# Two graph layers in one pipelined kernel: another order of the engines' work

**Profiler page.** How to read it: one execution, slowest core, us unless ns; L and a number is a source line. 1 busy time by engine, 2 the same in 40 slices (tenths; PEclk the granted TensorE clock), 3 DMA queues, 4 the chain that set the end, 5 groups by cost and what they waited for, 6 DMA issues and landing times.

```text
span 1468.6 us, 45667 instructions
## 1 busy us (share of the span) xinstructions
PE 1288.1 (88%) x16832; PEld 947.2 (64%) x16832; DVE 1096.5 (75%) x2405; ACT 811.0 (55%) x1885; POOL 912.4 (62%) x1145
## 2 busy tenths in 40 slices
PE   4699998888998888898888898888899888899874
PEld 3566666666676666676666676666666666667642
DVE  5777777778777778777777877777877777877753
ACT  4555556555556555645655655655555655555532
POOL 3556666666666666666666666666666666666554
PEclk9899999999999999999999999999999999999987
DMA  7221122221122222112222112222112222111210
GB/s 223 63 63 55 32 70 71 61 71 54 36 64 71 62 70 67 40 46 71 71 61 71 43 39 71 71 61 71 54 31 69 71 61 71 54 38 54 59 35 33
DMA packets 174966, 91.12 MB, mean 62 GB/s; under 512 B 138064, under 2 KB 166608, under 8 KB 174928
## 3 DMA queue, kind: packets, MB, share of 16 engines
q1 hardware_dynamic: 174928, 90.60, 21.4%
HBM read 40.25 MB, written 12.58 MB: 36 GB/s over the span
## 4 chain that ended last, share of the span: by engine, by line
PE 23%; issue 22%; DVE 19%; POOL 13%; ACT 10%; DMA 6%; SPq 5%; DVEq 1%; POOLq 0%; ACTq 0%
PE bank L414 9%; PE bank L465 7%; DMA qx_both<-q_both 5%; ACT px_hi L704 4%; POOL x_res L869 4%; SPq L317 4%; PE bank L386 4%; POOL ea L784 4%; DVE stats L898 3%; PE bank L401 3%; DVE c_E L978 2%; POOL d_half_E L804 2%; DVE q_both L1001 2%; DVE stats_F L898 2%; DVE stats_E L898 2%
## 5 line engine op out<-in xcount | busy, mean ns | idle before, releaser
L414 PE MATMUL bank<-w_hi,hT_E 128*64 128x384 f16 x1536 | 210.3, 343 | 1.2 <-DVE hT_E L909 0.9
L465 PE MATMUL bank<-k_hi,qx_both 128*128 128x64 f16 x1536 | 101.4, 218 | 114.2 <-DMA qx_both<-q_both 114.2
L414 PE MATMUL bank<-w_hi,hT_F 128*64 128x384 f16 x1536 | 200.2, 329 | 0.0
L376 PE MATMUL bank<-hT_A,w_hi 128*128 128x256 f16 x1152 | 193.1, 275 | 0.0
L804 POOL TENSOR_TENSOR d_half_E<-d_full,d_half_E 128x384 f16<-128x384 f32 x128 | 115.5, 916 | 109.7 <-ACT d_half_E L592 109.7
L969 DVE TENSOR_TENSOR d_full<-bank,bias_rows 128x384 f32<-128x384 f32 x256 | 136.5, 553 | 60.2 <-PE bank L414 59.4
L465 PEld LDWEIGHTS bank<-k_hi,qx_both 128*128 128x128 f16 x1536 | 97.0, 115 | 121.8 <-issue 110.1
L1068 DVE TENSOR_TENSOR px_lo<-bank,px_hi 64x384 f16<-64x384 f32 x256 | 142.2, 555 | 36.4 <-ACT px_hi L704 29.4
L631 ACT ACTIVATE s<-s 128x768 f32<-128x768 f32 x64 | 53.8, 843 | 202.8 <-POOL s L811 202.8
L376 PE MATMUL bank<-hT_A,w_lo 128*128 128x256 f16 x576 | 158.7, 275 | 7.2 <-POOL hT_A L855 7.2
L804 POOL TENSOR_TENSOR d_half_F<-d_full,d_half_F 128x384 f16<-128x384 f32 x128 | 114.7, 917 | 70.3 <-ACT d_half_F L592 70.3
(11 more groups left out here) (141 smaller groups left out, 3787.4 us busy)
## 6 DMA issues: line engine op xcount, KB each, us to landing
x_ln<-x SPq DMA_DIRECT2D x32, 384.0 KB, 3.1
x_res<-x SPq DMA_DIRECT2D x32, 384.0 KB, 3.2
qx_both<-q_both SPq DMA_DIRECT2D x128, 96.0 KB, 2.3
x_mid<-x_res SPq DMA_DIRECT2D x32, 384.0 KB, 2.7
x_old<-x_mid SPq DMA_DIRECT2D x32, 384.0 KB, 2.9
out<-c_F SPq DMA_DIRECT2D x32, 384.0 KB, 2.5
adj<-adj SPq DMA_DIRECT2D x64, 64.0 KB, 2.7
adjs<-adj SPq DMA_DIRECT2D x31, 128.0 KB, 3.1
```

Of the source, the lines that this page charges most:

```text
L376: last = nc.tensor.matmul(out_ap, wh[:, w, c, m * P:(m + 1) * P], h_[:, c, hh, node0:node0 + nodes], start=(n == 0), stop=(n == 3 * C - 1))
L414: last = nc.tensor.matmul(out[side * N:(side + 1) * N, 0:D], h_[:, c, hh, at], wh[:, wround(r, which), c, :], start=(n == 0), stop=(n == 3 ...
L465: last = nc.tensor.matmul(dst, qx[qh][:, c * UG + graph, slot:slot + 2, :].rearrange("p h q -> p (h q)"), k_half[kh][:, c, graph * N:(grap ...
```

**Starting point.**

| | before |
|---|---|
| time, median of 3 | 1467.26 us (1465.34 to 1470.32) |
| the profiled execution: its time, its span | 1470.29 us, 1468.6 us |
| TensorE matmuls busy | 1288.1 us (88%) |
| VectorE busy | 1096.5 us (75%) |
| GpSimd busy | 912.4 us (62%) |
| ScalarE busy | 811.0 us (55%) |
| chain that ended last: DMA of q / its issue on the queue | 5% / 4% |

**Reference program.**

```python
h = relu(layernorm(x))
q, k, v = (split_heads(h @ W + b) for W, b in ((Wq, bq), (Wk, bk), (Wv, bv)))
scores = einsum('bhqd,bhkd->bhqk', q, k) / sqrt(32) + beta * adj
probs = softmax(where(adj > 0, scores, -9e15))
x = x + merge_heads(einsum('bhqk,bhkd->bhqd', probs, v))

h = relu(layernorm(x))
for wl, bl, ws, bs, wr, br, g, b in two_rounds:          # "E", then "F"
    a = softmax(einsum('bid,bjd->bij', h, h) / sqrt(384))
    delta = a * adj
    attn = delta / (sum(delta, -1) + 1e-10)
    ctx = (attn * upper) @ (h @ wl.T + bl) + diag(attn) * (h @ ws.T + bs) + (attn * lower) @ (h @ wr.T + br)
    h = relu(layernorm(ctx) * g + b)
x = x + h
```

**Change tried.** Six reorderings; no operation is added or taken away.

- TensorE: the transposes of E's input come ahead of v (they were behind it), and E's projections for tile 0 ahead of the scores (they were behind them, ahead of the similarities).
- PSUM banks: `FILLS` follows that order.
- ScalarE: the last ReLU of the output unit moves behind F's turned input; the high half of E's turned input comes ahead of v's; E's projection halves come ahead of the exponentials.
- VectorE: the three groups of low halves of q and k come first, then the low half of E's turned input, and then the last layer norm, the mask and v's low half, which were mixed with them; E's projection sums come ahead of the score sums.
- GpSimd: the residual of the output unit moves behind the low half of F's turned input; E's low projection halves ahead of the subtraction of the maxima.

```diff
 FILLS = (
-    [("QK", k) for k in range(3)] + [("V", 0), ("V", 1), ("TE", 0), ("TE", 1), ("TF", 0), ("TF", 1)]
-    + [("S", k) for k in range(4)] + [("DE", k) for k in range(3)] + [("U", 0)] + [("DF", k) for k in range(6)]
+    [("QK", k) for k in range(3)] + [("TE", 0), ("TE", 1), ("V", 0), ("V", 1), ("TF", 0), ("TF", 1)]
+    + [("DE", k) for k in range(3)] + [("S", k) for k in range(4)] + [("U", 0)] + [("DF", k) for k in range(6)]
...
@@ TensorE
+                if live(uE):
+                    pe.wait_ge(sem["z1"], due("z1", uE))
+                    transposes(i, "TE", "E", z1, uE)
                 if live(u0):
                     for t in range(T):
                         wait_bank(pe, i, "V", t)
                         dense(ps("V", t)[:, 0:D], WV, hT["A"], t).then_inc(filled["V"], 1)
-                if live(uE):
-                    pe.wait_ge(sem["z1"], due("z1", uE))
-                    transposes(i, "TE", "E", z1, uE)
                 if live(uF):
                     pe.wait_ge(sem["zE"], due("zE", uF))
                     transposes(i, "TF", "F", c_s["E"], uF)
-                if live(u0):
-                    scores(i, u0)
                 if live(uE):
...
                     pe.wait_ge(sem["tE_lo"], due("tE_lo", uE))
                     pe.nop(nofuse=True)
                     weigh(i, "DE", "E", 0, 0)
+                if live(u0):
+                    scores(i, u0)
...
@@ ScalarE
                 if live(uF):
                     norm_apply("E", uF, c_s["E"], c_s["E"], "zE")
-                if live(uO):
-                    act.wait_ge(sem["yb"], due("yb", uO))
-                    nc.scalar.activation(c_s["F"][:, :, :], c_s["F"][:, :, :], ACT.Relu).then_inc(sem["clipped"], 1)
                 if live(u0):
                     query_key_hi(u0, 2)
+                if live(uE):
+                    relu_hi("TE", "E", uE, "tE_hi")
+                if live(u0):
                     for t in range(T):
                         act.wait_ge(filled["V"], nth("V", u0, t))
...
-                if live(uE):
-                    relu_hi("TE", "E", uE, "tE_hi")
...
+                if live(uO):
+                    act.wait_ge(sem["yb"], due("yb", uO))
+                    nc.scalar.activation(c_s["F"][:, :, :], c_s["F"][:, :, :], ACT.Relu).then_inc(sem["clipped"], 1)
+                if live(uE):
+                    weigh_hi("E", uE, 0)
                 if live(u0):
                     exp_scores(u0, 0)
-                if live(uE):
-                    weigh_hi("E", uE, 0)
...
@@ GpSimd
+                if joint_live(v):
+                    side_adjacency(v)
+                if live(uF):
+                    for c in range(C):
...
+                                                hT["F"][:, c, 0, :], ALU.subtract).then_inc(sem["tF_lo"], 1)
                 if live(uO):
                     pool.wait_ge(sem["x1_moved"], due("x1_moved", uO))
                     pool.wait_ge(sem["clipped"], due("clipped", uO))
...
-                if joint_live(v):
-                    side_adjacency(v)
-                if live(uF):
-                    for c in range(C):
...
+                if live(uE):
+                    weigh_lo("E", uE, 0)
                 if live(u0):
                     subtract_max(u0, 0)
-                if live(uE):
-                    weigh_lo("E", uE, 0)
-                if live(u0):
                     subtract_max(u0, 1)
...
@@ VectorE
                 if live(u0):
                     query_key_lo(u0, 0)
+                if live(u0):
+                    query_key_lo(u0, 1)
+                    query_key_lo(u0, 2)
+                if live(uE):
+                    relu_lo("TE", "E", uE, "tE_hi", "tE_lo")
                 if live(uO):
                     dve.wait_ge(sem["rstdF"], due("rstdF", uO))
...
                 if live(u0):
-                    query_key_lo(u0, 1)
-
                     dve.wait_ge(sem["adj0_in"], due("adj0_in", u0))
...
-                    query_key_lo(u0, 2)
...
-                if live(uE):
-                    relu_lo("TE", "E", uE, "tE_hi", "tE_lo")
+                if is_first(uE):
+                    dve.wait_ge(bias_scaled, 1)
+                if live(uE):
+                    weigh_full("DE", "E", 0, uE, 0)
                 if live(u0):
                     dve.wait_ge(sem["madd"], due("madd", u0))
                     score_sums(u0, 0)
                     score_sums(u0, 1)
-                if is_first(uE):
-                    dve.wait_ge(bias_scaled, 1)
-                if live(uE):
-                    weigh_full("DE", "E", 0, uE, 0)
```

More of the change, by code:

```diff
@@ L815, in body @@
                 u0, uE, uF, uO, v = i, i - 1, i - 2, i - 3, i - 1
[L816 to L820, removed]
                 if joint_live(v):
@@ L828, in body @@
                                                 hT["F"][:, c, 0, :], ALU.subtract).then_inc(sem["tF_lo"], 1)
+                if live(uO):
+                    pool.wait_ge(sem["x1_moved"], due("x1_moved", uO))
+                    pool.wait_ge(sem["clipped"], due("clipped", uO))
+                    nc.gpsimd.tensor_tensor(c_s["F"][:, :, :], c_s["F"][:, :, :], x1_old[:, :, :], ALU.add)\
+                        .then_inc(sem["out_ready"], 1)
                 if is_first(uE):
@@ L832, in body @@
                         .then_inc(bias_scaled, 1)
-                if live(u0):
-                    subtract_max(u0, 0)
                 if live(uE):
@@ L837, in body @@
                 if live(u0):
+                    subtract_max(u0, 0)
                     subtract_max(u0, 1)
```

**Estimate beforehand.** TensorE was taken to bound the kernel. Replacing a 3.57 us wait by about 1.4 us saves 2.2 us in each of 31 to 32 iterations, about 69 us: 1398 us, range 1372 to 1432 us.

**Effect.** The edit saved 3.0% of the run time.

| | before | after |
|---|---|---|
| time, median of 4 | 1466.3 us (1464.82 to 1470.32) | 1422.3 us (1421.15 to 1424.29) |
| the profiled execution: its time, its span | 1470.29 us, 1468.6 us | 1421.67 us, 1420.0 us |
| mean granted TensorE clock | 0.951 | 0.982 |
| TensorE matmuls busy | 1288.1 us | 1267.3 us |
| VectorE busy | 1096.5 us | 1134.4 us |

The ratio is 0.9697, with a 95% interval of 0.9674 to 0.972: 44.0 us faster.

What follows compares the result with a forecast made beforehand.

Steps and rivals of the forecast that it cites:

- the shorter waits: TensorE, each iteration: 3.57 us of waiting for q replaced by about 1.4 us, 2.2 us saved, about 69 us in all.
- The copy of q would land under the projections: TensorE before the scores: tile 0's stacked matmuls, 3.05 us, cover q's spread copy, so the 3.57 us wait goes.
- A new wait of about 1.4 us: TensorE after the transposes, done 708.23 us: waits for the first layer's turned input's low half, done 709.43 us; 1.4 with signalling.
- the later stages follow TensorE and open no second wait: Stages after TensorE's new wait: assumed no further wait; half the saving lost to new waits downstream would give 1432 us.
- The feared other side: Turned input's low half comes late behind ScalarE and VectorE; TensorE waits over 4 us, about 1482 us; chance of slower 0.05.

**Why the prediction was right, and where its sum was not.**

**The main cause of the measured outcome.** The kernel became 44.0 us faster mainly because TensorE's clock stopped falling. Before, TensorE stood idle for 3.8 us in each iteration, waiting for the copy of q; after most of these waits its granted clock was 0.50 (1.2 GHz) for a stretch, and such an iteration took 43.9 to 44.7 us instead of 42.40. With 18 useless matmuls laid into that wait, and every order as before, the clock's mean rose from 0.951 to 0.981, the iterations took 42.4 us each, and the kernel ended at 1437.3 us beside 1471.2: 33.9 us without any earlier score. The change breaks the one wait into four of 0.26 to 1.08 us, after none of which the clock falls (1.00 between 100 and 1340 us). The other 10 us or so go with an iteration that is 0.27 us shorter at the full clock, 42.13 us instead of 42.40. A sum by the mean clock alone would put the whole gain down to it: 0.982 over 1420.0 us against 0.951 over 1468.6 us is 26 us lost instead of 72 us, if each microsecond counts with the share of the clock that it lacked. That sum counts too much, as for the filled wait it gives 45 us where 33.9 us were measured. The Trainium skill, on the page "TensorE: Matmul & The Clock Gate", section "HAM oscillation — how this bites in real kernels", describes this pattern, bursts of matmuls with waits between them that bring the throttle back in each round. The trace of the kernel before agrees for most rounds, with 0.50 after the wait that ended at 667.33 us, but not for each: after a wait of the same length, at 712.06 us, the clock stayed at 1.00. What decides between the two no run here shows.

**The direction and the range held; the sum did not.** 69 us were predicted, 1398 us, and 44.0 us came. That the time lies in the range of 1372 to 1432 us is luck: the shorter waits, the only gain that the prediction counted, gave about 9 us (0.27 us in each of 32 iterations), which alone would have left the kernel at about 1458 us, an estimate. The clock, which it did not count, gave the rest. Point by point:

- The copy of q would land under the projections and the old wait go: right, 1.0 us instead of 114.2 us.
- A new wait of about 1.4 us for the low half of the turned input: right in place and cause, 1.08 us.
- "I take it that the later stages follow TensorE and open no second wait": this is the step that failed. Three more waits opened, 0.93, 0.65 and 0.26 us, and with the first they make 2.92 us against 3.84 us. TensorE is also 0.53 us longer busy in an iteration at the full clock with the same matmuls (39.09 us of 42.13, before 38.56 of 42.40). Part of that are the transposes of the next input, 34.4 us in all instead of 27.8: their weight loads stop midway for VectorE's projection sums, 10.4 us in 28 waits, a fifth wait that does not show as idle time of the matmuls. So an iteration without a drop of the clock became only 0.27 us shorter, 9 us in 32, where 2.2 us had been put down.
- The clock stood in no term of the sum. It gave what the waits did not.

**Why the later stages did not follow.** After the change the iteration is a loop through VectorE, GpSimd and ScalarE, with TensorE waiting for it. The score sums stand on VectorE behind the last layer norm, the mask and v's low half; from there the way goes over the similarity maxima, the next norm's statistics, GpSimd, the attention on ScalarE and the halves of the probabilities to the low projection halves on which TensorE waits. And it goes on, to the statistics behind the attention, the first layer's norm, the last halves of k and the low half of the turned input, with which it began 42.13 us earlier. These lines of the changed kernel's timeline (start us, us, engine: DVE is VectorE, ACT ScalarE, POOL GpSimd) show where it passes from engine to engine, up to TensorE's wait that ends at 770.66 us:

```profile
744.78 0.95 DVE L928 TENSOR_REDUCE side_sum<-ea 128x12 f32<-128x768 f32 x1 [1.96 <-POOL ea L785]
746.80 1.28 ACT L614 ACTIVATE attn<-ea,rden 128x128 f32<-128x128 f32 x4 [2.49 <-issue]
...
754.92 0.69 DVE L945 TENSOR_TENSOR aT<-bank,aT 128x512 f16<-128x512 f32 x1 [0.46 <-ACT aT L626]
756.11 0.98 ACT L592 CAST d_half_E<-d_full 128x384 f16<-128x384 f32 x2 [1.22 <-DVE d_full L969]
756.69 1.78 POOL L805 TENSOR_TENSOR d_half_E<-d_full,d_half_E 128x384 f16<-128x384 f32 x2 [0.97 <-ACT d_half_E L592]
760.42 0.56 DVE L898 BATCH_NORM_STATS2 stats<-x_res 128x6 f32<-128x384 f32 x1 [0.39 <-POOL x_res L869]
765.08 0.22 POOL L764 TENSOR_SCALAR ve_E<-mv_E 128x2 f32<-128x2 f32 x1 [1.12 <-DVE mv_E L902]
766.45 1.31 ACT L574 ACTIVATE c_E<-c_E,shift_E,rstd_E 128x384 f32<-128x384 f32 x2 [1.43 <-POOL shift_E L775]
768.51 0.88 DVE L1001 SCALAR_TENSOR_TENSOR k_lo<-bank,param_cols,k_hi 128x256 f16<-128x256 f32 x2 [1.62 <-ACT k_hi L639]
```

Between these lines the engine that the way runs on stands idle for no more than 0.1 us at a time, and at none of them does it wait for TensorE. (The attention starts when VectorE's reciprocal has ended, at 746.72 us.)

VectorE has got longer on this way without any new operation: it is busy for 1134.4 us instead of 1096.5. The mean of the scaling of the similarity maxima, 128x4 values, went from 0.36 to 1.18 us, that of the last step of the last layer norm from 0.61 to 1.00 us, that of the first step of the mask from 0.38 to 0.73 us (its second step went from 0.60 to 0.49). That this loop sets the time was tried on the smallest of them: with the scaling on ScalarE the iteration went from 42.13 to 41.38 us and the kernel to 1399.0 us, 0.950 of the kernel before instead of 0.970, and TensorE's matmuls were the same. From the other side, with TensorE's new order alone and the other engines as before, the kernel took 1602.8 us in one run, as VectorE then stood 6.9 us in each iteration before its first score sum. Without the other engines' new order the kernel loses 9 per cent.

The scaling lasted until GpSimd's subtraction beside it ended, 740.06 against 740.04 us in the iteration shown, and it did so before the change too, where it only began later in the subtraction (timeline of the kernel before):

```profile
719.61 1.48 POOL L811 TENSOR_TENSOR s<-s,s_max 128x768 f32<-128x768 f32 x1
...
720.71 0.41 DVE L921 TENSOR_SCALAR u_nmax<-u_max 128x4 f32<-128x4 f32 x1
```

In the changed kernel it begins 0.28 to 0.29 us behind the subtraction's start in each iteration of the steady part and takes 1.21 us; before the change it began 1.03 to 1.15 us behind and took 0.35 to 0.47 us. In either kernel it ends 0.02 to 0.03 us behind the subtraction. Once, near the end of the changed kernel, nothing runs on GpSimd beside it, and it takes 0.17 us. The Trainium skill, on the page "SBUF — State Buffer", section "SBUF: two separate sides", says that VectorE and GpSimd share a pair of ports under an exclusive lock, so that of a GpSimd operation and a VectorE operation that needs the pair (one in a two-port mode, or one with two inputs in SBUF) the later stands still until the other is done. The ends of these two agree with that. The two other lengthened steps now run beside GpSimd's low halves of the second layer's turned input: there the layer norm's takes 1.03 us, beside nothing 0.61, and the mask's 0.76 us, beside nothing 0.28. So the same cause is likely, but no run tried it.

**The feared other side**, over 4 us of wait for the turned input, did not come with the whole change, where that wait was 1.08 us; with TensorE's order alone it was 3.74 us.

**What to carry to other kernels.**

Read the granted clock after each recurring idle stretch of TensorE before pricing it: an idle stretch costs its own length and, where the clock falls behind it, part of the work that follows, and several short waits can be cheaper than one long one, as four of 2.92 us together were here. Laying matmuls whose result is overwritten into the wait is a cheap way to tell the two prices apart. When a wait is closed on the busiest engine, add up the loop through the other engines too, with the collisions of VectorE and GpSimd in the new order; it, and not the freed time, may be the next bound.

**What was not expected of the hardware.**

A VectorE operation on 128x4 values took 1.21 us in nearly every iteration beside a GpSimd operation, and 0.17 us where GpSimd did nothing beside it; in another order of the same work, which let it begin later beside the same GpSimd operation, it took 0.36 us on average. And useless matmuls, 3.09 us of them in each iteration, made the kernel 2.3 per cent faster.
